# An attention phase whose batches run into one another, with a new order of the steps of every head

## The chip, the cores and the metric

The kernel runs on one core of a Trainium2 chip. The metric is the device time of one execution in microseconds. Four engines compute: TensorE (PE: matmuls and transposes, written to PSUM), VectorE (DVE), ScalarE (ACT) and GpSimd (POOL). SyncE (SP) issues the copies (DMAs) here. Every engine takes its own instructions in the order in which they are written, and waits on semaphores for the others.

## What is computed

Three phases, one after the other, over 8 batches: a token phase (sine and cosine features times a matrix), an attention phase, and a mixture of experts. Only the second is changed. It works on 544 rows (512 tokens and 32 rows of text) of 192 numbers per batch:

```
x = layernorm(h)                                  # 544 x 192
q, k, v = x @ w_qkv[head]                         # 12 heads of 64
attn = softmax(q @ k.T / 8)                       # 544 x 544 per head
h = h + concat(attn @ v) @ w_o                    # summed over heads
```

Products keep more precision than one pass gives: an operand is split in a high part (written by ACT) and a low part (what is left, by DVE), and several products are summed.

## The kernel before

`attn_phase` writes the same list of steps for all engines, each engine in an order of its own. The steps of a head n:

- **S n i**, i = 0 to 4: the scores of one tile of queries (128 rows, the last 32) against all 544 keys. PE writes them to a score buffer (4 matmuls of 272 columns), DVE takes the negative maximum, ACT the exponential with its row sum. Then the score buffer is free.
- **T n i**, i = 0 to 5: transposes of the probabilities by PE to a bank (T 0 the last 32 rows, T 1 to 5 a column block each); ACT writes the high part, DVE the low one, and the bank is free. All T of a head wait for all five S of it.
- **PV n t**, t = 0 to 4: values times transposed probabilities, summed in `at_o`; after t = 4 ACT copies `at_o` to `at_o_s`.
- **Y n**: the output projection, tiles 0 to 3 to a score buffer, tile 4 to a bank. DVE adds tiles 0 and 1 to h, ACT scales tiles 2 to 4 and POOL adds those.
- **QK p m**: queries (m = 0) or keys (m = 1) of the pair p of heads, to a score buffer; high part by ACT, low part by DVE, then ten DMAs by SP put them into the stacked operands that the S of the pair wait for.

Once per batch: **V t** (t = 0 to 4), the values of all heads for one tile (10 matmuls of 384 columns, two copies by ACT, two subtractions by DVE), to `at_o` and the banks; **TR m**, transposes of the normalised rows of the next batch; **LS, LM, LA i**, its layer norm on DVE (sums, moments, apply). Between LM and LA POOL works out `rstd`; in POOL's program that stands between the additions of head 5 and those of head 6.

There are two score buffers and two banks. Each is taken in turn, so a user of a score buffer waits until the user two before it is read out. That is `wait_slot_free` and `wait_bank_free`.

`ATTN_STAGES` gives the order: for each engine a line of tokens for stages n that are even and one for odd. In stage n the token S stands for head n, T and P0, P1 for head n-1, p2 to p4 and Y for head n-2, Q for half a QK, E0 to E4 for what `extra_steps` puts there. Stages 0 to 13 make a batch: in stages 0 and 1 there is no head before, in 12 and 13 no S any more:

```
for n in range(NH + 2):
    for token in ATTN_STAGES[engine][n % 2].split():
        ...
        elif 0 <= head < NH:
            steps.append(...)
```

On every engine the batches are a loop (`Fori(0, NB)`) of that list, after a prologue with TR and QK 0 of batch 0.

Of the kernel before, what the change touches and what calls it, by code (L numbers as in the profile page):

```python
# [24 lines left out]
P = 128  # L25
# [22 lines left out]
class Tally:  # L48
# [11 lines left out]
    def wait(self, eng, it, k):  # L60

        eng.wait_ge(self.sem, it * self.per + (self.per + k))
# [238 lines left out]
def take_wait(eng, taken):  # L301
# [21 lines left out]
def attn_order(engine):  # L323


    steps = []
    for n in range(NH + 2):
        for token in ATTN_STAGES[engine][n % 2].split():
            name, i = token[0], int(token[1:] or 0)
            head = n - {"T": 1, "P": 1, "p": 2, "Y": 2}.get(name, 0)  # L330
            if name == "E":
                steps += extra_steps(n, i)
            elif name == "Q":
                if n // 2 + 1 < NP:
                    steps.append(("QK", n // 2 + 1, n % 2))
            elif 0 <= head < NH:
                steps.append(("Y", head) if name == "Y" else ("PV" if name in "pP" else name, head, i))
    return steps


def extra_steps(n, i):

    if n == 0:
        return [("V", i)]
    if n in (6, 7, 8):
        return [(("LS", "LM", "LA")[n - 6], i)]
    if n == 10 and i in (2, 3):
        return [("TR", i - 2)]  # L350
    if n == 11 and i in (2, 3):
        return [("QK", 0, i - 2)]
    return []


def attn_phase(nc, sem, h, aps):
# [5 lines left out]
    slot_of = {s: i for i, s in enumerate(x for x in steps if x[0] in ("TR", "QK", "S", "Y"))}  # L362
    bank_of = {s: i for i, s in enumerate(x for x in steps if x[0] in ("T", "Y"))}
    slot_users = list(slot_of)
    PRO = [("TR", 0), ("TR", 1), ("QK", 0, 0), ("QK", 0, 1)]
    qk_index = {s: i for i, s in enumerate(x for x in steps if x[0] == "QK")}
    NSLOT, NBANK = len(slot_of), len(bank_of)
    with ExitStack() as ctx:
# [43 lines left out]
        v_full = Tally(sem("at_v_full"), NTILE)  # L412
# [13 lines left out]
        pro_full = sem("at_pro_full")  # L426
        block = ctx.enter_context(nc.Block())

        def stack_count(p):

            return (p + 1) // 2 * STACK

        def pair_before(p):
            return (p - 1) % NP

        def full_wait(eng, it, step):
            if ahead(it):
                eng.wait_ge(pro_full, PRO.index(step) + 1)
            else:
                slot_full.wait(eng, it, slot_of[step] + 1)  # L440
# [10 lines left out]
        def slot_view(k, tq, width):  # L451
            return slots[k % 2][0:tq, :, 0:width]

        def v_halves(t):

            return [o_ps[:, a, :] for a in range(2)] if t % 2 == 0 else [banks[a][:, :] for a in range(2)]

        def wait_slot_free(eng, b, k):

            for back in range(1, NSLOT + 1):  # L460
                if (k - back) % NSLOT % 2 == k % 2:
                    break
            unit = slot_users[(k - back) % NSLOT]
            kind = unit[0]
            tally, count = {
                "TR": lambda: (tr_l, unit[1] + 1),
                "QK": lambda: (proj_l, qk_index[unit] + 1),
                "S": lambda: (exp_ok, unit[1] * NTILE + unit[2] + 1),
                "Y": lambda: (added, unit[1] + 1),
            }[kind]()  # L470
            if kind == "Y":
                scaled_ok.wait(eng, b, 2 * unit[1] + 1 - (scaled_ok.per if k < back else 0))
            tally.wait(eng, b, count - (tally.per if k < back else 0))

        def wait_bank_free(eng, b, k):
            prev = (k - 2) % NBANK
            unit = list(bank_of)[prev]
            if unit[0] == "T":
                ptr_l.wait(eng, b, unit[1] * 6 + unit[2] + 1 - (ptr_l.per if k < 2 else 0))
            else:  # L480
                scaled_ok.wait(eng, b, 2 * unit[1] + 2 - (scaled_ok.per if k < 2 else 0))

        @block.sync
        def _(sp):
            stacked[0].start(sp, STACK)
            stacked[1].start(sp)
# [4 lines left out]
            def stack(it, p):  # L491
# [3 lines left out]
                proj_l.wait(sp, it, qk_index[("QK", p, 0)] + 1)  # L495
# [5 lines left out]
                proj_h.wait(sp, it, qk_index[("QK", p, 1)] + 1)  # L501
# [4 lines left out]
            sp.wait_ge(zeros_ok, 4)  # L506
            stack(-1, 0)
            with sp.Fori(0, NB) as b:
                for p in [*range(1, NP), 0]:
                    stack(b, p)  # L510

            sp.wait_ge(stacked[0].sem, (NB + 1) * stacked[0].per)

        @block.gpsimd
        def _(pool):
# [14 lines left out]
            with pool.Fori(0, NB) as b:  # L530
                for n in range(NH):
                    if n == 6:
                        ln.scale(pool, b)
                    for t in range(2, NTILE):

                        pool_added.wait(pool, b, 3 * (n - 1) + t - 1)
                        if t != 3:
                            scaled_ok.wait(pool, b, 2 * n + 1 + t // 4)
                        take_wait(pool, ln.taken)
                        row = rows_of(h, b, t)  # L540
                        pool.tensor_tensor(row, scaled[0:TQ[t], n % 2, t - 2, :], row,  # L541
                                           ALU.add).then_inc(pool_added.sem, 1)

        @block.scalar
        def _(act):
            for s in (v_h, exp_ok, ptr_h, o_out, scaled_ok):
                s.start(act)
            tr_h.start(act, 2)
            proj_h.start(act, 2)
            act.wait_ge(ident_ok, 5)  # L550

            def run(order, b):
                for step in order:
                    kind = step[0]
                    if kind == "TR":
                        full_wait(act, b, step)
                        src = slots[slot_of[step] % 2][:, :, :].rearrange("p a n -> p (a n)")[:, 0:N]
                        act.activation((x1s if step[1] else x0h)[:, :], src, ACT.Copy).then_inc(tr_h.sem, 1)
                    elif kind == "V":
                        t = step[1]  # L560
                        v_full.wait(act, b, t + 1)
                        for a in range(2):
                            src = v_halves(t)[a][0:TQ[t], 0:6 * HD].rearrange("p (h n) -> p h n", n=HD)
                            last = act.activation(v_s[0:TQ[t], t, 6 * a:6 * a + 6, 0:HD], src, ACT.Copy)
                        last.then_inc(v_h.sem, 1)
                    elif kind == "QK":
                        p, m = step[1:]
                        full_wait(act, b, step)

                        if not ahead(b):  # L570
                            stacked[pair_before(p) % 2].wait(act, b, stack_count(pair_before(p)))
                        act.activation(qk_h[:, m, :].rearrange("p (a n) -> p a n", a=2), slot_view(slot_of[step], P, HALF),
                                       ACT.Copy, scale=(0.125 if m == 0 else 1.0)).then_inc(proj_h.sem, 1)
                    elif kind == "S":
                        n, i = step[1:]
                        tq = TQ[i]
                        max_ok.wait(act, b, n * NTILE + i + 1)
                        act.activation(prob[0:tq, n % 2, i, :].rearrange("p (a n) -> p a n", a=2),  # L578
                                       slot_view(slot_of[step], tq, HALF), ACT.Exp, bias=negmax[0:tq, n, i:i + 1],
                                       accum_out=rowsum[0:tq, n, i:i + 1]).then_inc(exp_ok.sem, 1)  # L580
                    elif kind == "T":
                        n, i = step[1:]
                        bank_full.wait(act, b, bank_of[step] + 1)
                        for dst, src in transposed(pt_h, bank_of[step], i):
                            last = act.activation(dst, src, ACT.Copy)  # L585
# [30 lines left out]
            run(PRO[2:], -1)  # L616
# [3 lines left out]
            with act.Fori(0, NB) as b:  # L620
# [771 lines left out]
```

## Time and profile before

| | us |
|---|---|
| median of 3 runs | 2632.05 (2631.26 to 2632.74) |
| the profiled execution, its own time | 2633.86 |
| its span | 2632.1 |
| PE busy in it | 2463.6 (94%) |
| DVE busy, ACT busy | 1775.5, 1479.1 |
| one batch of attention, 1094.4 to 1255.7 us | 161.3, PE busy 150.6, DVE 112.7, ACT 114.5 |

The span runs from the first to the last instruction; 1.8 us of the execution's own time lie outside it. Matmuls are pipelined and their ends are modelled, so that a busy PE is not a PE at its best pace: where pace matters, the starts of its instructions are to be compared.

### The profile page before, as it was taken

The page shows a single profiled execution, that of the slowest core. Times are in us where ns is not written, and L with a number is a line of the kernel's source. Part 1 is how long each engine was busy: PE and PEld are TensorE (multiplying, and loading weights), DVE is VectorE, ACT ScalarE, POOL GpSimd, SP SyncE. Part 2 cuts the span into 40 slices and gives each one's busy share as a digit, 9 for nine tenths or more (in the row PEclk, how much of TensorE's full clock was granted, in tenths as well). Part 3 has the DMA queues.
Part 4 walks back from the last instruction along what each step waited for, and adds up shares of the span by engine and source line. Part 5 has one row for each costly group of instructions (what it writes and reads, how often), then busy time and mean ns, then how long its engine had stood idle before and what let it go on. Part 6 is the DMA issues. An engine that isn't in the chain of part 4 may idle for free. (4 is left out here: it accounts for less than half of the span.)

```text
span 2632.1 us, 50631 instructions
## 1 busy us (share of the span) xinstructions
PE 2463.6 (94%) x16424; PEld 2228.4 (85%) x16424; DVE 1775.5 (67%) x3345; ACT 1479.1 (56%) x3125; POOL 238.1 (9%) x371
## 2 busy tenths in 40 slices
PE   8999999977989999899999989999789999999999
PEld 8999999976878878788887878878668988898888
DVE  8988888855767767577676767767664355435543
ACT  4444444425767767677676767767564354435442
POOL 0000000000111111111111110111210011001000
PEclk9999999998999999999999999999989999999999
DMA  3000000012212222121221212122310000000000
GB/s 120 20 20 20 16 20 20 8 54 65 57 44 56 53 52 65 44 64 45 57 52 44 65 44 65 44 57 60 96 47 7 6 0 6 6 6 0 6 6 6
DMA packets 52332, 100.43 MB, mean 38 GB/s; under 512 B 9264, under 2 KB 13872, under 8 KB 50864
## 3 DMA queue, kind: packets, MB, share of 16 engines
q1 hardware_dynamic: 52144, 98.11, 14.4%
q8 instruction: 95, 1.56, 0.3%
q14 instruction: 93, 0.76, 0.1%
HBM read 26.49 MB, written 3.34 MB: 11 GB/s over the span
## 5 line engine op out<-in xcount | busy, mean ns | idle before, releaser
L228 PE MATMUL tok_acc<-tok_w,tok_feat 128*128 128x192 f32 x3456 | 565.5, 327 | 10.5 <-ACT tok_feat L183 10.5
L228 PEld LDWEIGHTS tok_acc<-tok_w,tok_feat 128*128 128x128 f32 x3456 | 564.0, 191 | 11.7 <-issue 10.5
L673 DVE TENSOR_REDUCE at_negmax<-at_slot 128x1 f32<-128x544 f32 (+1 forms) x480 | 341.8, 712 | 149.4 <-PE at_slot L781 148.2
L680 DVE TENSOR_TENSOR at_pt_l<-at_bank,at_pt_h 128x512 fp32r<-128x512 f32 (+3 forms) x672 | 364.0, 554 | 77.4 <-ACT at_pt_h L585 67.0
L578 ACT ACTIVATE at_prob<-at_slot,at_negmax 128x544 f32<-128x544 f32 (+1 forms) x480 | 341.5, 711 | 129.8 <-DVE at_negmax L673 128.7
L585 ACT ACTIVATE at_pt_h<-at_bank 128x512 fp32r<-128x512 f32 (+3 forms) x672 | 317.8, 488 | 116.0 <-PE at_bank L802 98.5
L802 PE MATMUL at_bank<-at_ident,at_prob 128*128 128x128 f32 (+1 forms) x1920 | 294.0, 275 | 31.4 <-DVE at_pt_l L680 29.0
L802 PEld LDWEIGHTS at_bank<-at_ident,at_prob 128*128 128x128 f32 (+1 forms) x1920 | 205.1, 131 | 71.4 <-issue 62.8
L541 POOL TENSOR_TENSOR h<-at_scaled,h 128x192 f32 (+1 forms) x288 | 162.7, 593 | 1132.9 <-ACT at_scaled L605 1132.9
L779 PE MATMUL at_slot<-at_k_s,at_q_s 128*128 128x272 f32 (+1 forms) x960 | 225.6, 317 | 22.5 <-issue 16.4
L183 ACT ACTIVATE tok_feat<-tok_turn 128x1024 f32<-128x1024 f32 x96 | 101.6, 1058 | 233.4 <-PE tok_acc L228 215.2
L814 PE MATMUL at_o<-at_pt_h,at_v_s 128*128 128x272 f32 x960 | 211.2, 301 | 0.0
L156 DVE SCALAR_TENSOR_TENSOR tok_turn<-tok_x,tok_freq,tok_whole 128x512 f32<-128x512 f32 x240 | 169.7, 748 | 46.4 <-ACT tok_feat L186 25.4
L781 PE MATMUL at_slot<-at_k_l,at_q_z 128*128 128x272 f32 (+1 forms) x960 | 199.5, 289 | 0.0
L814 PE MATMUL at_o<-at_pt_l,at_v_s 128*128 128x272 f32 x960 | 198.6, 288 | 0.0
L779 PEld LDWEIGHTS at_slot<-at_k_s,at_q_s 128*128 128x128 f32 (+1 forms) x960 | 133.9, 174 | 64.7 <-issue 37.1
L828 PE MATMUL at_slot<-at_wo,at_o_s 128*128 128x192 f32 x768 | 142.9, 329 | 11.1 <-ACT at_o_s L589 6.4
L814 PEld LDWEIGHTS at_o<-at_pt_h,at_v_s 128*128 128x128 f32 x960 | 148.6, 189 | 1.9
L814 PEld LDWEIGHTS at_o<-at_pt_l,at_v_s 128*128 128x128 f32 x960 | 150.3, 188 | 0.0
L781 PEld LDWEIGHTS at_slot<-at_k_l,at_q_z 128*128 128x128 f32 (+1 forms) x960 | 142.4, 174 | 3.0
L828 PEld LDWEIGHTS at_slot<-at_wo,at_o_s 128*128 128x128 f32 x768 | 122.5, 190 | 16.4 <-issue 8.0
L1208 DVE TENSOR_TENSOR ff_y<-ff_slot,ff_b 128x192 f32<-128x192 f32 x64 | 19.9, 353 | 172.3 <-PE ff_slot L1317 172.3
(181 smaller groups left out, 4300.7 us busy)
## 6 DMA issues: line engine op xcount, KB each, us to landing
at_k_s<-at_qk_h SPq DMA_DIRECT2D x196, 136.0 KB, 2.4
at_q_s<-at_qk_h SPq DMA_DIRECT2D x98, 136.0 KB, 2.3
at_q_s<-at_q_l SPq DMA_DIRECT2D x98, 136.0 KB, 2.4
at_q_z<-at_qk_h SPq DMA_DIRECT2D x98, 136.0 KB, 2.4
tok_x<-in_x_dram SPq DMA_DIRECT2D x40, 256.0 KB, 2.7
tok_w<-in_w_tok_dram SPq DMA_DIRECT2D x4, 1152.0 KB, 9.7
out_dram<-h SPq DMA_DIRECT2D x8, 384.0 KB, 2.7
at_prob<-in_w_qkv_dram SPq DMA_DIRECT2D x2, 1152.0 KB, 6.6
```

The costliest lines, as they stand in the source:

```text
L156: dve.scalar_tensor_tensor(turn[:, s, jj, :], x[:, c, :], freq[:, j:j + 1], whole[:, jj, :], ALU.mult, ALU.subtract).then_inc(turn_ok.sem, 1)
L228: last = pe.matmul(acc[t][:, 0:D], feat[:, s, kind, jj, t * P:(t + 1) * P], w[:, k, :], start=(k == 0), stop=(k == NKU - 1))
L541: pool.tensor_tensor(row, scaled[0:TQ[t], n % 2, t - 2, :], row, ALU.add).then_inc(pool_added.sem, 1)
L578: act.activation(prob[0:tq, n % 2, i, :].rearrange("p (a n) -> p a n", a=2), slot_view(slot_of[step], tq, HALF), ACT.Exp, bias=negmax[0:tq ...
L585: last = act.activation(dst, src, ACT.Copy)
L673: dve.tensor_reduce(negmax[0:tq, n, i:i + 1], slot_view(slot_of[step], tq, HALF), AXXY, ALU.max, negate=True).then_inc(max_ok.sem, 1)
L680: last = dve.tensor_tensor(dst, src, high.bitcast(F32), ALU.subtract)
L779: pe.matmul(slot[0:tq, a, 0:HALF], q_s[:, par, e, q], k_s[:, par, e, k], start=True, stop=False)
L781: last = pe.matmul(slot[0:tq, a, 0:HALF], q_z[:, par, e, q], k_l[:, par, k], start=False, stop=True)
L802: last = pe.transpose(bank[0:kw, t * P:(t + 1) * P], prob[:, n % 2, t, (i - 1) * P:(i - 1) * P + kw], ident[:, :])
L814: last = pe.matmul(o_ps[:, a, 0:HALF], v_s[:, t, n, :], pt[:, t, a * HALF:(a + 1) * HALF], start=(t == 0 and pt is pt_h), stop=(t == NTILE ...
L828: last = pe.matmul(dst, o_s[:, rows], wo[:, n, :], start=True, stop=True)
```

## The change

The list of a batch now has 12 stages and begins with stage 2: 2 to 11, then 0 and 1, which belong to the next batch as far as their S, V and QK go. The T, PV and Y of heads 10 and 11 stand in these same stages 0 and 1. Each step carries its turn: 0 for this batch, 1 for the next.

```diff
-    for n in range(NH + 2):
-        for token in ATTN_STAGES[engine][n % 2].split():
+    for n in [*range(2, NH), 0, 1]:
+        following = 1 if n < 2 else 0
+        for token in ATTN_STAGES[engine][n if n < 2 else 2 + n % 2].split():
             name, i = token[0], int(token[1:] or 0)
             head = n - {"T": 1, "P": 1, "p": 2, "Y": 2}.get(name, 0)
+            turn = following - (head < 0)
+            head %= NH
...
-    if n == 0:
-        return [("V", i)]
+    if n == 1:
+        return [(1, ("V", i))]
```

The order of every stage is new. One line of PE's:

```diff
-    "tensor": ("S0 p2 p3 E0 p4 S1 T0 T1 S2 T2 E1 Q T3 E2 S3 P0 T4 Y E3 S4 T5 E4 P1",
...
+        "S0 E0 T1 E1 S1 p2 T2 p3 p4 S2 T0 S3 T3 T4 S4 P0 P1 E2 T5 Q E3 Y E4",
```

V goes to score buffers, no longer to `at_o` and the banks. It stands in stage 1. A token D there makes a place with nothing in it, so that the two score buffers change roles once more:

```diff
-    slot_of = {s: i for i, s in enumerate(x for x in steps if x[0] in ("TR", "QK", "S", "Y"))}
+    slot_at = places(steps, "TR", "QK", "S", "V", "Y", "N")
```

The loop has 7 turns. Before it stands the part of the list with turn 1 alone, for batch 0; after it the part with turn 0 alone, for batch 7. TR, QK and the layer norm of a batch after the last are gone. All engines but POOL and SP have this form (POOL and SP have a loop of 7 and a rest too):

```diff
-            with pe.Fori(0, NB) as b:
+            run(steps[:pro], -1, 1)
+            pe.wait_ge(w_lo, 2)
+            pe.wait_ge(zeros_ok, 4)
+            run(steps[pro:], -1, 1)
+            pe.wait_ge(w_in[2], 16)
+            with pe.Fori(0, NB - 1) as b:
                 run(steps, b)
+            run(steps, NB - 1, 0)
```

How the instructions stand, at three places. First PE at the end of the loop, before the change: the last PV of head 11, its Y, and the branch back, behind which the first S of the next batch stands.

```order
L814 MATMUL at_o<-at_pt_h,at_v_s 128x272 x2
L814 MATMUL at_o<-at_pt_l,at_v_s 128x272 x2
L62 REGISTER_ALU
L828 MATMUL at_slot<-at_wo,at_o_s 128x192 x4
L62 REGISTER_ALU
L828 MATMUL at_bank<-at_wo,at_o_s 32x192
L838 REGISTER_ALU
L838 COMPARE_AND_BRANCH
```

The same engine and place after the change: S 0 3 of the next batch, PV 11 0 and 1 around Y 10, and T of head 11. Lines 856 and 858 are the scores, 870 and 875 the transposes, 890 PV, 904 Y, 843 QK and 832 V.

```order
L856 MATMUL at_slot<-at_k_s,at_q_s 128x272 x2
L858 MATMUL at_slot<-at_k_l,at_q_z 128x272 x2
L63 REGISTER_ALU
L870 MATMUL at_bank<-at_ident,at_prob 128x32 x4
L870 MATMUL at_bank<-at_ident,at_prob 32x32
L63 REGISTER_ALU
L875 MATMUL at_bank<-at_ident,at_prob 128x128 x4
L63 REGISTER_ALU
L843 MATMUL at_slot<-at_x0h,at_w0h 128x272 x2
```

The tail of a batch, which stood alone, has moved between the scores of the next one; the branch comes after Y 11 as before, but stage 1 with its V lies ahead of it.

Second, ACT at the head of its loop, before the change (the exponential of S 0 0 follows the table):

```order
L620 UNCONDITIONAL_BRANCH
L620 ISA
L578 ACT_TABLE_LOAD
L578 ACTIVATE at_prob,at_rowsum<-at_slot,at_negmax 128x544
L62 ISA
L564 ACTIVATE at_v_s<-at_o 128x6x64 x2
```

And after it (the copy for T 1 1, then the exponential of S 2 0):

```order
L705 UNCONDITIONAL_BRANCH
L705 ISA
L663 ACTIVATE at_pt_h<-at_bank 128x512
L63 ISA
L656 ACTIVATE at_prob,at_rowsum<-at_slot,at_negmax 128x544
```

The table load has moved ahead of the loop, to the first exponential of the prologue.

Third, DVE at the turn from stage 7 to 8, before the change: the last LM, two maxima (S 8 0 and S 8 1), the first LA.

```order
L268 BN_AGGR at_mv<-at_stats 32x2
L62 REGISTER_ALU
L673 TENSOR_REDUCE at_negmax<-at_slot 128x1
L62 REGISTER_ALU
L673 TENSOR_REDUCE at_negmax<-at_slot 128x1
L62 ISA
L282 TENSOR_SCALAR at_hn<-h,at_mv,at_rstd 128x192
```

After it: the last steps of stage 7, Y 5 (line 778) and, behind one maximum (S 8 0), the first LA.

```order
L757 TENSOR_REDUCE at_negmax<-at_slot 32x1
L63 REGISTER_ALU
L764 TENSOR_TENSOR at_pt_l<-at_bank,at_pt_h 32x512
L63 REGISTER_ALU
L778 SCALAR_TENSOR_TENSOR h<-at_slot,at_rinv,h 128x192 x2
L63 REGISTER_ALU
L757 TENSOR_REDUCE at_negmax<-at_slot 128x1
L63 ISA
L285 TENSOR_SCALAR at_hn<-h,at_mv,at_rstd 128x192
L285 ISA
```

Y 5 has moved to the end of stage 7, and LA one maximum forward.

## Rows read from the trace of the kernel before

**Rows 1.** Waits of PE, 600 to 1890 us: us in total, times, longest.
```profile
PE at_bank L802 <- DVE at_pt_l L680: 28.1, 78, 1.0
PE at_slot L766 <- ACT at_prob L578: 22.7, 40, 1.1
```

**Rows 2.** Timeline of PE: S 0 0, S 2 0 (batch 0); S 2 0, Y 11 (batch 7).
```profile
611.73 0.82 PE L779 MATMUL at_slot<-at_k_s,at_q_s 128*128 128x272 f32 x2 [5.57 <-DMA at_k_s<-at_qk_h]
...
636.75 0.49 PE L779 MATMUL at_slot<-at_k_s,at_q_s 128*128 128x272 f32 x2
...
1760.65 0.49 PE L779 MATMUL at_slot<-at_k_s,at_q_s 128*128 128x272 f32 x2
...
1894.64 0.51 PE L828 MATMUL at_bank<-at_wo,at_o_s 128*32 128x192 f32 x2
```

**Rows 3.** Busy time per engine in windows, granted clock: a batch, two pairs, batch start.
```profile
1094.40:1255.70 161.30, 150.64 (x1081) 131.68 (x1081) 112.69 (x224) 114.48 (x277) 21.77 (x38) 0.99 0.23 54
...
1142.30:1165.70 23.40, 22.73 (x172) 20.11 (x171) 16.98 (x33) 17.85 (x45) 3.44 (x7) 1.00 0.26 62
...
1189.10:1213.40 24.30, 23.14 (x173) 20.17 (x172) 20.10 (x45) 17.93 (x45) 4.88 (x9) 1.00 0.25 59
...
1094.50:1097.90 3.40, 3.40 (x12) 3.40 (x13) 0.72 (x1) 2.09 (x3) 0.00 (x0) 0.50 0.04 10
```
The columns: window, its length, busy time (and instructions) of PE, PEld, DVE, ACT, POOL, then the granted clock, the DMA share and GB/s.

**Rows 4.** Timeline of PE and ACT from batch 4 to 5.
```profile
1251.38 1.54 PE L828 MATMUL at_slot<-at_wo,at_o_s 128*128 128x192 f32 x8 [0.81 <-ACT at_o_s L589]
1255.67 0.51 PE L779 MATMUL at_slot<-at_k_s,at_q_s 128*128 128x272 f32 x2 [2.31 <-issue]
1256.25 1.28 ACT L578 ACT_TABLE_LOAD   x1 [2.28 <-issue]
```

**Rows 5.** Timeline of PE: Y, S 4, T 5, PV 1; then S, PV, QK, PV.
```profile
1150.62 1.47 PE L828 MATMUL at_slot<-at_wo,at_o_s 128*128 128x192 f32 x8
...
1152.46 0.44 PE L779 MATMUL at_slot<-at_k_s,at_q_s 128*32 128x272 f32 x2
...
1153.16 0.60 PE L802 MATMUL at_bank<-at_ident,at_prob 128*32 128x128 f32 x4
1153.51 0.50 PE L814 MATMUL at_o<-at_pt_h,at_v_s 128*128 128x272 f32 x2
...
1154.11 0.41 PE L779 MATMUL at_slot<-at_k_s,at_q_s 128*128 128x272 f32 x2
...
1154.60 0.41 PE L814 MATMUL at_o<-at_pt_h,at_v_s 128*128 128x272 f32 x2
...
1155.61 0.41 PE L766 MATMUL at_slot<-at_x0h,at_w0h 128*128 128x272 f32 x2
...
1156.86 0.41 PE L814 MATMUL at_o<-at_pt_h,at_v_s 128*128 128x272 f32 x2
```

**Rows 6.** Groups of instructions by shape, 1100 to 1240 us.
```profile
L578 ACT ACTIVATE at_prob<-at_slot,at_negmax 128x544 f32<-128x544 f32 x47 | 33.6, 714 | 13.3 <-DVE at_negmax L673 13.1
L673 DVE TENSOR_REDUCE at_negmax<-at_slot 128x1 f32<-128x544 f32 x46 | 32.8, 713 | 11.5 <-PE at_slot L781 11.3
L680 DVE TENSOR_TENSOR at_pt_l<-at_bank,at_pt_h 128x512 fp32r<-128x512 f32 x44 | 30.2, 687 | 3.7 <-ACT at_pt_h L585 3.0
L585 ACT ACTIVATE at_pt_h<-at_bank 128x512 fp32r<-128x512 f32 x44 | 26.2, 596 | 6.1 <-PE at_bank L802 5.6
```
The columns: line, engine, operation, tiles and shapes, count, busy us and mean ns of one, idle time before them and what ended it.

**Rows 7.** Timeline, V 0 of batch 5 on ACT and DVE.
```profile
1258.25 0.86 ACT L564 ACTIVATE at_v_s<-at_o 128x384 fp32r<-128x384 f32 x2
...
1259.37 1.01 DVE L659 TENSOR_TENSOR at_v_s<-at_o,at_v_s 128x384 fp32r<-128x384 f32 x2
```

**Rows 8.** Timeline of POOL: additions of head 5, then rstd.
```profile
1188.26 1.68 POOL L541 TENSOR_TENSOR h<-at_scaled,h 128x192 f32 x3 [10.04 <-ACT at_scaled L605]
1190.49 0.24 POOL L274 TENSOR_SCALAR at_rstd<-at_mv 128x5 f32<-128x5 f32 x1 [0.55 <-DVE at_mv L268]
1190.81 1.19 POOL L276 TENSOR_TENSOR at_rstd<-at_rstd 128x5 f32<-128x5 f32 x1
```

More of the change, by code:

```diff
@@ L60, in wait @@
     def wait(self, eng, it, k):
[L62 removed]
+        if not ahead(it):
+            eng.wait_ge(self.sem, it * self.per + (self.per + k))
+        elif it * self.per + self.per + k > 0:
+            eng.wait_ge(self.sem, it * self.per + self.per + k)
 def tok_phase(nc, sem, h, aps):
@@ L334, in attn_order, with amounts, places @@
                 if n // 2 + 1 < NP:
-                    steps.append(("QK", n // 2 + 1, n % 2))
-            elif 0 <= head < NH:
-                steps.append(("Y", head) if name == "Y" else ("PV" if name in "pP" else name, head, i))
+                    steps.append((following, ("QK", n // 2 + 1, n % 2)))
+            elif name == "D":
+                if n == 1:
+                    steps.append((following, ("N",)))
+            else:
+                steps.append((turn, ("Y", head) if name == "Y" else ("PV" if name in "pP" else name, head, i)))
     return steps
 def extra_steps(n, i):
-    if n == 0:
-        return [("V", i)]
+    if n == 1:
+        return [(1, ("V", i))]
     if n in (6, 7, 8):
-        return [(("LS", "LM", "LA")[n - 6], i)]
+        return [(1, (("LS", "LM", "LA")[n - 6], i))]
     if n == 10 and i in (2, 3):
-        return [("TR", i - 2)]
+        return [(1, ("TR", i - 2))]
     if n == 11 and i in (2, 3):
-        return [("QK", 0, i - 2)]
+        return [(1, ("QK", 0, i - 2))]
     return []
+def amounts(order, table, only):
+    first, counts, last = 0, {}, None
+    for turn, step in order:
+        if step not in table:
+            continue
+        if only is None or turn == only:
+            counts[step], last = 1, step
+        elif last is None:
+            first += 1
+        else:
+            counts[last] += 1
+    return first, counts
+def places(order, *kinds):
+    own = [step for _, step in order if step[0] in kinds and (step[0] != "PV" or step[2] == NTILE - 1)]
+    return {step: i for i, step in enumerate(own)}
 def attn_phase(nc, sem, h, aps):
@@ L449, in transposed, with slot_view @@
             return [(dst[0:kw, i - 1, 0:NX], bank[0:kw, :])]
[L451 to L464, printed above, removed]
+        def slot_view(step, tq, width):
+            return slot(step)[0:tq, :, 0:width]
@@ new lines, in user_before, with wait_slot_free @@
+        def user_before(users, k, only):
+            for back in range(2, k + 1, 2):
+                unit = users[k - back]
+                if unit[0] != "N" and (only is None or turn_of[unit] == only):
+                    return unit, False
+            if only == 1:
+                return None, False
+            return next(x for x in users[len(users) - 2 + k % 2::-2] if x[0] != "N"), True
+        def wait_slot_free(eng, it, step, only):
+            unit, earlier = user_before(slot_users, slot_at[step], only)
+            if unit is None:
+                return
@@ L465, in wait_slot_free @@
             tally, count = {
                 "TR": lambda: (tr_l, unit[1] + 1),
[L467 to L477, printed above, removed]
+                "V": lambda: (v_l, v_low_at[unit] + 1),
@@ new lines, in wait_slot_free, with wait_bank_free @@
+                "QK": lambda: (proj_l, proj_low_at[unit] + 1),
+                "S": lambda: (exp_ok, exp_at[unit] + 1),
+                "Y": lambda: (added, added_at[unit] + 1),
+            }[unit[0]]()
+            if unit[0] == "Y":
+                scaled_ok.wait(eng, it, 2 * unit[1] + 1 - (scaled_ok.per if earlier else 0))
+            tally.wait(eng, it, count - (tally.per if earlier else 0))
+        def wait_bank_free(eng, it, step, only):
+            unit, earlier = user_before(bank_users, bank_of[step], only)
+            if unit is None:
+                return
@@ L533, in _ @@
                         ln.scale(pool, b)
[L534 to L542, printed above, removed]
+                    add(b, n)
@@ L544, in _, with run @@
+            for n in range(NH):
+                add(NB - 1, n)
         @block.scalar
         def _(act):
[L546 to L549, printed above, removed]
             act.wait_ge(ident_ok, 5)
-            def run(order, b):
-                for step in order:
+            def run(order, it, only=None):
+                (_, tr_n), (_, v_n), (_, proj_n), (_, exp_n), (_, high_n), (_, o_n) = (
+                    amounts(act_steps, t, only) for t in (tr_at, v_at, proj_at, exp_at, high_at, o_out_at))
+                for turn, step in order:
@@ L565, in run @@
-                        last.then_inc(v_h.sem, 1)
+                            last = act.activation(dst[:, a], src[:, a], ACT.Copy)
+                        last.then_inc(v_h.sem, v_n[step])
                     elif kind == "QK":
                         p, m = step[1:]
[L568 to L573, printed above, removed]
+                        slot_wait(act, it, step)
@@ L627, in _, with run @@
             ln.start(dve, True)
-            tr_l.start(dve, 2)
-            proj_l.start(dve, 2)
             dve.wait_ge(ident_ok, 5)
-            def run(order, b):
-                for step in order:
+            def run(order, it, only=None):
+                (_, tr_n), (_, v_n), (_, proj_n), (_, max_n), (_, low_n), (_, rinv_n) = (
+                    amounts(dve_steps, t, only) for t in (tr_low_at, v_low_at, proj_low_at, max_at, low_at, rinv_at))
+                for turn, step in order:
```

312 lines of the change are left out of this document (175 added, 137 removed), and 16 rows, old and new, of the table ATTN_STAGES.

## Prediction

> **What bounds the kernel now.** The windows come first. A batch of attention takes 161.3 us, in which PE is busy 150.6, DVE 112.7 and ACT 114.5 [rows 3]. PE is what the phase lasts, and the other two have a good fourth of their time free. From S 2 0 of batch 0 to that of batch 7 the timeline gives (1760.65 - 636.75) / 7 = 160.56 us a batch, and from the last of these to the end of Y 11 134.5 us [rows 2]. So the phase from the first S 2 0 on is 1123.9 + 134.5 = 1258.4 us, and that is what the change works on.
>
> A busy PE hides its own stalls, since matmuls overlap, so I take its pace from starts [rows 5]: S 0.49, PV 0.50, QK 1.25, T 0.35, Y with its tile in a bank 1.84. A step behind a transpose starts late: PV 1 took 0.60 to the next start. A head is 5 S + 5 PV + 6 T + QK + Y = 2.5 + 2.5 + 2.2 + 1.25 + 1.84 = 10.3 us, and with some six changes from transposes to products at 0.10 it is 10.9. A pair of heads would be 21.8 us. It takes 23.4 [rows 3], so 1.6 us of every pair is waiting. The waits name the places [rows 1]: transposes for the low parts of DVE (28.1 us over 78 times), QK for an exponential (22.7 us over 40 times).
>
> A batch without any stall would be 12 x 10.9 + V (five times 10 matmuls of 384 columns; 1.75 each by 384/272 of QK's 1.25) 8.75 + TR 1.5 = 141 us. It takes 160.6. Six pairs explain 9.6 us of the 19.6 lost; the other 10 are at the seam: the last PV waits for a low part, Y 11 for the copy of `at_o` (0.81 us), the loop's jump gives 2.31 us in which PE waits for nothing that the profile shows [rows 4], and at the start of batch 3 the granted clock is 0.50 (1.2 GHz instead of 2.4), where S 0 0 takes double time [rows 3]. At the start the S of head 0 have only V beside them.
>
> **The change, part by part.** No matmul of a whole batch is removed or added. What can be gained is the 19.6 us.
>
> *Steady heads.* A score buffer is bound for: S from its start to the end of its last matmul 0.65, maximum 0.71, exponential 0.71 and the read of its sum, together 0.80, and three handovers of 0.05: 2.32 us [rows 5, 6]. A bank: 0.60 + 0.59 + 0.68 + handovers = 2.0. QK: 2.9 (1.42 + 0.62 + 0.72). I put the new order of an even stage on PE's pace: S0 0, T1 0.52, S1 0.87, p2 1.46, T2 1.96, p3 2.31, p4 2.90, S2 3.40, T0 4.00, S3 4.39, T3 4.99, T4 5.42, S4 5.77, P0 6.36, P1 6.86, T5 7.36, Q 7.71, Y 9.07, end 10.91. Each second user of a buffer then comes after: S0 to S2 3.4, S1 to S3 3.5, S2 to S4 2.37, S3 to Q 3.3, Q to the next S0 3.2. All are above their chains. In the old order S1 to QK is 2.35 with two transposes of ACT and DVE between, and that is the wait of 22.7 us. I then walked ACT and DVE through their own new orders with the durations above, for an even and an odd stage. Two steps come late: T4 behind T0 in the even one and T5 behind T0 in the odd one, 0.1 us each. The pair comes to 22.0 us. The same walk over the old even stage puts its QK at 5.19 us behind S 0 where PE's starts say 5.1, so I trust it to about 0.1 a pair. ACT needs 17.9 and DVE 17.0 of these 22.0 [rows 3].
>
> *Seam.* Stages 0 and 1 with all tails, walked in the same way: a V holds its score buffer 1.92 + 0.86 + 1.01 + handovers = 3.9 us [rows 7], and the one two before it is 3.5 to 4.1 away with a T between. V3, S 1 2, S 1 3 and one T wait 0.57 us together. From S 0 0 to the end of Y 11 it is 2 x 10.9 + 8.75 + 0.6 = 31.1 us, the jump adds 2.45 (4.29 from Y 11 to the next start, less Y's own 1.84) [rows 4, 5]: 33.6. The copies of QK 1 1 are issued well within the 8 us before S 2 0: in the prologue it took 5.6 us [rows 2]. The waits for PV, Y and `at_o` are gone, since S and V lie between. ACT's table load of 1.28 us [rows 4] leaves the loop; were it still there, the first exponential would be behind by some 1.1 us.
>
> *The jump* is the place where a rule and a hope differ. PE and ACT stand still 2.31 and 2.28 us at the same place and for no semaphore [rows 4]. One could hope that filled queues hide it; I keep it, 7 x 2.45 = 17 us. The Trainium skill (Runtime: NRT & Kernel Launch, Instruction fetch mechanics) says that a taken branch to code outside the fetched window has to wait for a DMA of instructions before anything runs; by that it stays whatever the order around it, and the trace agrees. With the hope, the sum would be 17 us lower.
>
> *Layer norm of the next batch.* This is the part that gets worse. POOL reaches rstd only behind the additions of head 5. They start 2.4 us after Y 5 on PE, take 1.68, and rstd 1.5 more [rows 8]. Y 5 has moved to the end of stage 7, 1.84 us before S 8 0, so rstd is there at 0.6 + 1.7 + 1.5 = 3.85 us of stage 8, and LA 0 stands in DVE's queue at 1.4. DVE idles 2.4 us there, with S 8 1, T 7 1 and T 7 2 behind it, and all of LA (20.10 - 16.98 = 3.1 us of DVE [rows 3]) comes on top. Walked through, stage 8 ends 3.0 us late. Before, that pair was 0.9 longer than others. LS and LM: 0.3.
>
> *A batch after*: 33.6 + 5 x 22.0 + TR 1.5 + 3.0 + 0.3 = 148.4 us, 12.2 less than before. Seven of them give 85.
>
> *The last part.* From S 2 0 of batch 7: ten heads 110 less QK 0 and layer norm of a batch that is not there (2.7) = 107.3, then the tail of heads 10 and 11 alone: 10 us of PE and some 2.5 of waits for low parts and the copy of `at_o`. That is 119.8 for 134.5 before: 14.7 less.
>
> *The prologue.* S 0 0 is where it was, 611.7 [rows 2]. Then heads 0 and 1 of batch 0 run with V but with nothing between: S 0 2 and each second user after wait the full 2.32, S 0 4 waits for QK 1 0, V 1 to V 4 for one another at 3.9 per two. S 2 0 comes at some 641 instead of 636.75, and as PE works thinly, the clock of 1.2 GHz may last longer than before: up to 6 us more. I take 7 us loss (4 to 10).
>
> *Sum*: 85 + 14.7 - 7 = 93 less; 0.1 per pair for what the walk overlooks is 5. The profiled execution took 2633.9, so 2633.9 - 88 = 2546; it is 1.8 above the median of the runs, so **2544 us**.
>
> **The rivals.**
>
> *The order of the heads gives nothing.* The seam goes, but pairs stay at 23.4: a stall that is removed from QK comes back as a wait for low parts, of which there are more already [rows 1]. Against it stands the walk. It costs 46 pairs x 1.3 = 60: 2604 us. If half of it comes true, 2574.
>
> *The order is better than my walk.* The walk starts every instruction of DVE only after the whole duration of the one before. If these overlap a little, as the exponential and the read of its sum do, both late T may vanish, LA be half absorbed, and the prologue lose only 3: 2544 - 5 - 12 - 4 - 5 = 2518. With the jump hidden also, 2501.
>
> *Slower.* One mechanism: S 4 of each even stage is only 2.37 us behind S 2, on a chain of 2.32. ACT has the copy of `at_o_s` (0.61) and T 0 before the exponential of S 2, DVE has T 2 before its maximum. If both are late by a step, S 4, T 5, Q and Y slip by 0.6 + 0.7 = 1.3, and if that repeats in the odd stage, a head costs 1.3 more: 95 heads x 1.3 = 124, 2544 + 124 = 2668 us. It decides from 93 / 95 = 0.95 us a head. Against it, the walk has the maximum of S 2 done at 4.8 and ACT free for its exponential at 5.0, so that S 4 slips by 0.1 only.
>
> *No difference*: the seam's loss is kept because each engine has its own jump, and the heads gain nothing; that needs both of two mishaps.
>
> **How the numbers follow.** My forecast (2520 to 2572) has 0.62, the better order 0.12, the pairs that gain nothing or little (2572 to 2625) 0.20, no difference 0.02, slower 0.04. The range of 8 in 10 goes from 2512 to 2590: it holds the unknown prologue, the hope for a hidden LA, and the rival's half. A measurement of this kernel can tell some 0.2% (5 us) from no change. Faster 0.94, same 0.02, slower 0.04.
>
> **What the profile after would show.** Right: S 2 0 to S 2 0 148 us apart; pairs of 22.0; the jump of 2.3 us still there, and no clock of 0.50 behind it; PE waiting some 3 us in stage 8 for low parts, and DVE for `at_rstd` 2.4 us, seven times; waits of QK for exponentials nearly gone; S 2 0 of batch 0 at 641 to 647. Wrong: pairs of 23 and more with waits for low parts above 28 us, or waits of PE for V's low parts above 1 us a batch.

## The result, and the profile after

| | before | after |
|---|---|---|
| median, us | 2632.39 (2631.26 to 2633.03, 4 runs) | 2554.88 (2554.01 to 2557.86, 4 runs) |
| the profiled execution, and its span | 2633.86, 2632.1 | 2554.01, 2552.2 |

The ratio is 0.9708 [0.9696 to 0.972]: 77.5 us less where 88 were forecast, inside the range. The page of after, its head:

```profile
span 2552.2 us, 49877 instructions
...
PE 2421.5 (95%) x16394; PEld 2235.0 (88%) x16394; DVE 1772.3 (69%) x3321; ACT 1464.5 (57%) x3114; POOL 236.4 (9%) x369
```

Waits of PE in the attention phase, as [rows 1] (here 600 to 1825 us; the two lines of [rows 1] are for 600 to 1880 us, and up to 1890 the first is 29.0 us over 80 times), then those of DVE with a releaser on POOL (650 to 1690 us):

```profile
PE at_slot L856 <- issue: 18.5, 6, 3.4
PE at_bank L870 <- DVE at_pt_l L764: 11.3, 7, 1.6
PE at_slot L856 <- DMA at_k_s<-at_qk_h: 5.5, 1, 5.5
PE at_slot L856 <- ACT at_prob L656: 4.1, 5, 1.5
...
DVE at_hn L285 <- POOL at_rstd L279: 15.8, 7, 2.3
```

The 40 waits of QK for exponentials (22.7 us) are gone, and of the 78 of transposes for low parts (28.1 us) seven are left (11.3 us), all in stage 8. The large ones that remain are two forecast stalls, seven in stage 8 and six at the jump, and the one wait for copies in the prologue that was there before. The windows of after, as [rows 3]: from S 2 0 of batch 2 to that of batch 3, a pair of heads (stages 4 and 5), stage 8, and a low clock:

```profile
941.90:1092.30 150.40, 144.85 (x1081) 132.21 (x1081) 113.06 (x224) 112.60 (x276) 21.71 (x38) 0.99 0.24 57
965.40:987.40 22.00, 22.00 (x172) 20.26 (x171) 17.15 (x34) 17.95 (x46) 3.39 (x6) 1.00 0.28 66
1009.50:1022.80 13.30, 11.24 (x87) 10.14 (x86) 10.14 (x25) 8.97 (x24) 3.09 (x5) 1.00 0.01 2
942.80:946.20 3.40, 3.40 (x18) 3.40 (x17) 1.94 (x3) 1.52 (x4) 0.00 (x0) 0.50 0.01 5
```

The pair has the 172 matmuls of the one in [rows 3] and no idle time on PE; in stage 8 PE is idle for 2.1 us. The exact length of a stage I read from PE's starts: the first S of a stage to the first S of the next. From S 2 0 of batch 0 to that of batch 7, and the end:

```profile
642.67 0.51 PE L856 MATMUL at_slot<-at_k_s,at_q_s 128*128 128x272 f32 x2 [1.54 <-ACT at_prob L656]
...
1692.91 0.52 PE L856 MATMUL at_slot<-at_k_s,at_q_s 128*128 128x272 f32 x2
...
1814.23 0.51 PE L904 MATMUL at_bank<-at_wo,at_o_s 128*32 128x192 f32 x2
```

That is (1692.91 - 642.67) / 7 = 150.03 us a batch for 160.56 of before [rows 2], and 121.8 us for the last part (to 1814.74) for 134.5. The sum: 7 x 10.53 = 73.7 less, 12.7 less, and 5.9 more in the prologue, 80.5 us; the profiled executions differ by 79.9. Of the stages, a pair takes 21.98 (10.99 each), stage 8 13.28, stage 10 11.76, stage 11 12.25, stage 0 12.96, stage 1 21.5 to 22.0 with the jump behind it and 18.53 without it (the last time, when the loop ends). Between S 0 0 and S 2 0 of batch 3, PE waits for nothing but the jump.

The turn of the loop, on PE, ACT and DVE: Y 11, then S 2 0, the copy for T 1 1, the maximum of S 2 0:

```profile
938.42 0.51 PE L904 MATMUL at_bank<-at_wo,at_o_s 128*32 128x192 f32 x2
941.89 0.51 PE L856 MATMUL at_slot<-at_k_s,at_q_s 128*128 128x272 f32 x2 [2.96 <-issue]
...
943.30 0.60 ACT L663 ACTIVATE at_pt_h<-at_bank 128x512 fp32r<-128x512 f32 x1 [3.76 <-PE at_bank L875]
...
942.69 0.72 DVE L757 TENSOR_REDUCE at_negmax<-at_slot 128x1 f32<-128x544 f32 x1 [3.43 <-PE at_slot L858]
```

The table load of [rows 4] no longer stands there. Some 0.9 us after PE's start the clock is at 0.50 (the last window above); [rows 4] had 2.31 us without work, this has 2.96.

Stage 8 of batch 2 on DVE and POOL, as [rows 8]:

```profile
1010.32 0.72 DVE L757 TENSOR_REDUCE at_negmax<-at_slot 128x1 f32<-128x544 f32 x1 [0.40 <-PE at_slot L858]
1013.30 0.60 DVE L285 TENSOR_SCALAR at_hn<-h,at_mv,at_rstd 128x192 f32 x2 [2.26 <-POOL at_rstd L279]
...
1010.09 1.69 POOL L611 TENSOR_TENSOR h<-at_scaled,h 128x192 f32 x3 [9.31 <-ACT at_scaled L683]
1011.76 0.23 POOL L277 TENSOR_SCALAR at_rstd<-at_mv 128x5 f32<-128x5 f32 x1
1012.07 1.20 POOL L279 TENSOR_TENSOR at_rstd<-at_rstd 128x5 f32<-128x5 f32 x1
```

POOL works without a gap from the arrival of Y 5 to rstd; DVE stands 2.26 us behind one maximum, and PE's T 7 2 behind DVE.

### The profile page after: what moved, and what is told of

Read it like the earlier page. It is cut to its first block and busy times, and to the rows that moved or that the text cites. A ratio compares the mean times of both kernels' runs of the same rounds, so it can differ in the third digit from the quotient of the medians.

```text
span 2552.2 us, 49877 instructions
## 1 busy us (share of the span) xinstructions
PE 2421.5 (95%) x16394; PEld 2235.0 (88%) x16394; DVE 1772.3 (69%) x3321; ACT 1464.5 (57%) x3114; POOL 236.4 (9%) x369
## 5 line engine op out<-in xcount | busy, mean ns | idle before, releaser
L231 PEld LDWEIGHTS tok_acc<-tok_w,tok_feat 128*128 128x128 f32 x3456 | 563.4, 191 | 11.4 <-issue 10.2
L764 DVE TENSOR_TENSOR at_pt_l<-at_bank,at_pt_h 128x512 fp32r<-128x512 f32 (+3 forms) x672 | 358.4, 552 | 83.4 <-ACT at_pt_h L663 79.6
L875 PE MATMUL at_bank<-at_ident,at_prob 128*128 128x128 f32 (+1 forms) x1920 | 278.2, 275 | 4.1 <-ACT at_prob L656 3.2
L611 POOL TENSOR_TENSOR h<-at_scaled,h 128x192 f32 (+3 forms) x288 | 162.6, 593 | 1059.0 <-ACT at_scaled L683 957.5
L856 PE MATMUL at_slot<-at_k_s,at_q_s 128*128 128x272 f32 (+1 forms) x960 | 231.7, 323 | 30.0 <-issue 18.5
L875 PEld LDWEIGHTS at_bank<-at_ident,at_prob 128*128 128x128 f32 (+1 forms) x1920 | 217.4, 133 | 14.1 <-issue 8.7
L856 PEld LDWEIGHTS at_slot<-at_k_s,at_q_s 128*128 128x128 f32 (+1 forms) x960 | 139.1, 175 | 65.8 <-issue 40.6
L1194 ACT ACTIVATE ff_hid<-ff_slot,ff_b 128x256 f32<-128x256 f32 x192 | 73.6, 482 | 110.8 <-PE ff_slot L1320 110.8
```

The source lines that it names most:

```text
L231: last = pe.matmul(acc[t][:, 0:D], feat[:, s, kind, jj, t * P:(t + 1) * P], w[:, k, :], start=(k == 0), stop=(k == NKU - 1))
L764: last = dve.tensor_tensor(dst, src, high.bitcast(F32), ALU.subtract)
L856: pe.matmul(out[0:tq, a, 0:HALF], q_s[:, par, e, q], k_s[:, par, e, k], start=True, stop=False)
L875: last = pe.transpose(bank[0:kw, t * P:(t + 1) * P], prob[:, n % 2, t, (i - 1) * P:(i - 1) * P + kw], ident[:, :])
```

## The experiments

Every one starts from the changed kernel. Ratios are against the kernel before, measured beside it (medians 2632.4 to 2633.0). Line numbers are 3 higher in e2, e7 and e12.

| | median us | ratio |
|---|---|---|
| the change itself | 2554.88 | 0.9708 [0.9696 to 0.972] |
| e1 old order in stages 2 to 11 | 2656.79 | 1.0089 [1.0072 to 1.0106] |
| e7 old order in stages 2 to 10 | 2611.54 | 0.9918 [0.9902 to 0.9935] |
| e8 QK 0 1 some steps later | 2573.07 | 0.9773 [0.9757 to 0.979] |
| e2 seam taken apart | 2618.93 | 0.9944 [0.9927 to 0.996] |
| e12 seam apart, old order 2 to 11 | 2676.94 | 1.0169 [1.0152 to 1.0185] |
| e6 S 4 close behind S 2 | 2597.73 | 0.9866 [0.9849 to 0.9882] |
| e3 rstd ahead of head 5's additions | 2539.52 | 0.9636 [0.962 to 0.9652] |
| e4 loops written out | 2531.57 | 0.9618 [0.9602 to 0.9634] |
| e9 only PE's loop written out | 2547.2 | 0.9678 [0.9663 to 0.9694] |
| e5 e3 and e4 together | 2515.7 | 0.9554 [0.9538 to 0.957] |
| e10 e5 with QK 0 earlier | 2515.54 | 0.9557 [0.9544 to 0.9571] |

### What the order of the heads is worth: e1, e7, e8

e1 puts the three engines' old lines back in stages 2 to 11; stages 0 and 1 stay. PE's even line:

```diff
-        "S0 E0 T1 E1 S1 p2 T2 p3 p4 S2 T0 S3 T3 T4 S4 P0 P1 E2 T5 Q E3 Y E4",
+        "S0 p2 p3 E0 p4 S1 T0 T1 S2 T2 E1 Q T3 E2 S3 P0 T4 Y E3 S4 T5 E4 P1",
```

> The changed kernel with the old order of stages 2 to 11 (even and odd) on PE, ACT and DVE; seam, V in score buffers and loop stay new. If the order of the heads earns what the walk gave it (pairs of 23.4 us instead of 22.0 at four of five pairs, none at the pair with the layer norm, where the old order has no idle DVE): 5.6 us more per batch, 7 batches and a last part, about 2600 us. If the whole gain is the seam's: 2555.

Measured 2656.8, 57 us above what I expected. Waits of PE, 600 to 1900 us:

```profile
PE at_slot L856 <- DMA at_k_s<-at_qk_h: 36.0, 8, 5.5
PE at_bank L875 <- DVE at_pt_l L764: 19.9, 55, 1.0
```

S 0 0 of batch 2 on PE, and SP's last copies for it:

```profile
933.86 0.82 PE L856 MATMUL at_slot<-at_k_s,at_q_s 128*128 128x272 f32 x2 [4.36 <-DMA at_k_s<-at_qk_h]
...
929.68 2.39 SPq L572 DMA_DIRECT2D at_k_s<-at_qk_h  x4
```

The old order has QK 0 1 near the end of stage 11. Its copies used to be issued under stages 12 and 13. Now S 0 0 stands right behind stage 11 and waits 4.4 us for them, and stage 11 takes 18.1 us for 12.25. So e1 mixes two causes. e7 keeps the new line in stage 11 and the old ones in 2 to 10:

```diff
-        for token in ATTN_STAGES[engine][n if n < 2 else 2 + n % 2].split():
+        for token in ATTN_STAGES[engine][n if n < 2 else 4 if n == 11 else 2 + n % 2].split():
```

> As the run with the old order in stages 2 to 11, but stage 11 keeps the new line, so that QK 0 of the next batch stands as early as in the changed kernel. If that run was slow because S 0 0 waited for the copies of QK 0 1 (stage 11 of 18.1 us, 36 us of waits for the DMA): the wait is gone, and only what the order of the heads earns is left, 5.8 us a batch and 8 in the last part by the stages measured in that run: 49 us more than the changed kernel, about 2604. If the old order fits badly to the merged seam for another reason: near 2657.

Waits of PE, 600 to 1815 us:

```profile
PE at_bank L878 <- DVE at_pt_l L767: 16.6, 45, 1.0
PE at_slot L846 <- ACT at_prob L659: 13.9, 32, 0.7
```

Pairs take 23.4 again, with waits of the two kinds of [rows 1], and the wait for copies is left in the prologue alone. The order of the heads is worth 2611.5 - 2554.9 = 57 us. The other 45 us of e1 (2656.8 - 2611.5) come with the old line of stage 11, most of them by its late QK 0: 7 x 4.4 = 31 us of wait, and more of a low clock: in the phase it was at 0.50 for 58 us in e1 and 24 in e7. e8 tests the late QK 0 alone: the new order everywhere, but QK 0 1 (E3) a few steps later in stage 11:

```diff
-        "E0 S0 T1 E1 Q E2 p2 T2 S1 T3 E3 p3 p4 S2 T0 S3 E4 T4 T5 P0 S4 P1 Y",
+        "E0 S0 T1 E1 Q E2 p2 T2 S1 T3 p3 p4 S2 T0 S3 E4 T4 E3 T5 P0 S4 P1 Y",
```

> The changed kernel with one step moved on all three engines: QK 0 1 of the next batch stands behind T 4 of stage 11 (3.8 us before S 0 0) instead of behind T 3 (7.1 us before). If the seam carries only as long as copies that take 5.5 us land in time: S 0 0 waits 1.7 to 2.5 us for a DMA in each batch, 12 to 18 us in all and with it perhaps a lower clock, 2567 to 2580. If the copies are hidden anyway: 2555.

Waits of PE, 600 to 1815 us:

```profile
PE at_slot L856 <- DMA at_k_s<-at_qk_h: 14.4, 8, 5.5
```

The time is inside what was expected. The wait itself is shorter than expected, 1.3 us a batch and not 1.7 to 2.5 (14.4 less the 5.5 of the prologue, over seven). Stage 11 takes 14.0, so 1.75 x 7 = 12 us, and the rest is clock (stage 2 takes 13.6 where after had 12.6 at most). The changed order has next to no margin here: in after, the four copies of the keys for S 0 0 of batch 3 are issued from 1053.21 to 1055.08, the last one lands at 1057.52, and S 0 0 starts at 1057.77.

### What the seam is worth: e2, e12

e2 keeps the steps of stages 0 and 1 but writes first those that belong to the old batch, then those of the new:

```diff
-    return steps
+    seam = steps[whole:]
+    return steps[:whole] + [x for x in seam if x[0] == 0] + [x for x in seam if x[0] == 1]
```

> The changed kernel, but in stages 0 and 1 all steps of the old batch stand before all of the new one, on every engine, so that the batches do not run into one another; heads keep the new order. If running into one another hides the tail's waits (2.5 us) and those of S 0 and V without company (3 to 4 us): 6 us more per batch, 42 in all, about 2597 us. If the seam earns nothing and all comes from the order: 2555.

Waits of PE, 600 to 1900 us:

```profile
PE at_slot L859 <- ACT at_prob L659: 18.9, 18, 1.2
...
PE at_o L893 <- DVE at_pt_l L767: 6.1, 16, 0.5
```

Measured 2618.9: 64 us above the change, where 42 had been expected. Stages 11, 0 and 1 take 55.6 us together (25.34 + 9.77 + 20.5) and 46.8 after: 8.8 a batch, 62 for seven. The old tail's waits for low parts come back, and so do waits of S for exponentials, now that the S of head 0 stand without the tail between them. e12 does the same with the old order in stages 2 to 11, so what is left of the change is the form of the loop, V in score buffers, and the new lines of stages 0 and 1.

> The run with the separated seam (2618.9) with the old order of stages 2 to 11 as well: what remains of the change is V in score buffers, the lines of stages 0 and 1 and the loop of 7. If order and seam add up, apart from the copies of QK 0 that the tail covers again: pairs cost 1.4 more, 7 x 4.4 + 8 = 39 us more, about 2658, and above the kernel before by what V in score buffers costs without company (some 4 us a batch). If this is the kernel before in all that matters: 2633.

2676.9, 44 us above the kernel before. The order is worth 58 us here (2676.9 - 2618.9), as it was 57 with the seam merged; the seam is worth 65 with the old order (2676.9 - 2611.5; that kernel has the new stage 11) and 64 with the new one. So the two add, as long as QK 0 is early: against e1, where it is late, the seam is worth only 20 (2676.9 - 2656.8). The 44 are a price, and the trace of batch 4 shows for what:

```profile
1277.24 0.52 PE L859 MATMUL at_slot<-at_k_s,at_q_s 128*128 128x272 f32 x2 [1.13 <-ACT at_prob L659]
...
1279.66 0.82 PE L846 MATMUL at_slot<-at_x0h,at_w0h 128*128 128x272 f32 x2 [0.95 <-ACT at_prob L659]
...
1283.84 0.61 PE L835 MATMUL at_slot<-at_w0h,at_x0h 128*128 128x384 f32 x2 [0.64 <-DVE at_q_l L753]
...
1288.02 0.52 PE L859 MATMUL at_slot<-at_k_s,at_q_s 128*128 128x272 f32 x2 [1.22 <-ACT at_prob L659]
...
1306.42 0.39 PE L859 MATMUL at_slot<-at_k_s,at_q_s 128*128 128x272 f32 x1 [3.89 <-issue]
```

From S 0 0 to S 2 0 it was 22.8 us in the kernel before (1255.67 to 1278.51) and is 31.6 in e12 (1274.82 to 1306.42). Of the 8.8 more, 3.9 are the jump, which was behind Y 11 before and now stands between V's stage and stage 2; 3.9 are four waits, of S 0 2, a QK and S 1 1 for exponentials and of V 0 for a low part of QK; about 1.1 is a stretch at a clock of 0.50 (stage 0 takes 10.88 with one and 9.79 without). No V waits for the V two before it, so of the 8.8 us only the 0.6 of V 0 come from the score buffers of V. What costs more is that V has left stage 0, where it stood between the S of head 0, and nothing stands there in its place. Merged, that price is not paid, since the tail of heads 10 and 11 fills the place.

### Whether the slower rival was close: e6

PE alone issues S 4 before T 3 and T 4 in even stages, 1.6 us behind S 2 and no longer 2.4:

```diff
-        "S0 E0 T1 E1 S1 p2 T2 p3 p4 S2 T0 S3 T3 T4 S4 P0 P1 E2 T5 Q E3 Y E4",
+        "S0 E0 T1 E1 S1 p2 T2 p3 p4 S2 T0 S3 S4 T3 T4 P0 P1 E2 T5 Q E3 Y E4",
```

> The changed kernel, but in even stages PE writes S 4 before T 3 and T 4, 1.6 us behind S 2 instead of 2.4; ACT and DVE keep their order. If the distance between two users of a score buffer (a chain of 2.3 us) is what the new order earns by: S 4 waits 0.9 us in each even stage and T 3 and T 5 slip behind it, some 0.95 us for each of 39 even stages, 37 us, about 2592. If there is slack in the chain: 2555.

Waits of PE, 600 to 1815 us:

```profile
PE at_slot L856 <- ACT at_prob L656: 27.0, 42, 1.5
```

S 2, S 3 and S 4 in stage 4, on PE:

```profile
983.18 0.41 PE L856 MATMUL at_slot<-at_k_s,at_q_s 128*128 128x272 f32 x2
...
984.16 0.52 PE L856 MATMUL at_slot<-at_k_s,at_q_s 128*128 128x272 f32 x2
...
985.50 0.44 PE L856 MATMUL at_slot<-at_k_s,at_q_s 128*32 128x272 f32 x2 [0.57 <-ACT at_prob L656]
```

S 4 starts 2.32 us behind S 2, which is the chain that I had worked out, to the hundredth, and even stages take 11.96 us for 10.98. In the changed order S 4 comes 2.39 behind S 2 (968.93 to 971.32 in after) with no wait. The whole costs 43 us (37 expected). So the chain that the rival rests on is real; its two late steps do not occur in the changed order.

### The stall of stage 8: e3

POOL works out rstd ahead of the additions of head 5 and not behind them:

```diff
-                    if n == 6:
+                    if n == 5:
                         ln.scale(pool, b)
```

> The changed kernel with one line moved: POOL works out rstd before it adds head 5, not behind it. If DVE's idle 2.3 us in stage 8 comes from POOL standing behind Y 5: idle time gone, stage 8 some 11.6 us instead of 13.3, 1.7 us less per batch, about 2543 us. If stage 8 is long because of the applications' own work on DVE: within 2 us of 2555.

```profile
1004.17 0.24 POOL L277 TENSOR_SCALAR at_rstd<-at_mv 128x5 f32<-128x5 f32 x1 [5.74 <-DVE at_mv L271]
1004.49 1.19 POOL L279 TENSOR_TENSOR at_rstd<-at_rstd 128x5 f32<-128x5 f32 x1
```

15.4 us less by the medians, 13.8 by the profiled executions, of which 7 x 1.94 = 13.6 are stage 8. rstd is there some 2 us before the additions start (1007.73), the waits for it are gone, and stage 8 takes 11.34 for 13.28. LA's own 3.1 us of DVE cost PE 0.35 us. The clock gives nothing back here: it is at 0.50 for 24 us of the phase as in after, now all of it at the jumps.

### The jump: e4, e9, e5, e10

e4 writes out all five loops of the phase, with the same instructions in the same order:

```diff
-            with pe.Fori(0, NB - 1) as b:
+            for b in range(NB - 1):
```

> The changed kernel with the attention loops of all five engines written out seven times, so that no engine jumps between batches. If the 3.0 us behind Y 11 are the jump's and the stretch at a clock of 0.50 follows from it: 7 x (3.0 + 1.6) = 32 us less, about 2523. If the clock falls for another reason (the stall in stage 8): 21 less, 2534. If the time behind Y 11 is a wait for other engines and not the jump: 2555.

Stage 1 takes 18.53 us in every batch, so the jump cost 3.03 us six times. The low clock behind it is gone too; two stretches of 3.4 us are left, both in stage 8. But the gain is 23.3 us, not the 32 that were expected: there were six jumps and not seven, the two stretches stay, and stage 11 grew from 12.25 to 13.0 to 13.5 in four of the seven batches, 4 us in all. PE at S 0 0 of batch 2:

```profile
905.12 0.49 PE L856 MATMUL at_slot<-at_k_s,at_q_s 128*128 128x272 f32 x2 [1.22 <-issue]
...
899.22 2.53 SPq L572 DMA_DIRECT2D at_k_s<-at_qk_h  x4
```

And what the trace gives for the landing of these four copies:

```profile
DMA to landing us min/median/max: 2.4/2.6/3.9
```

The trace names no releaser for S 0 0, but its times do: the last copy is issued at 901.15 and lands at 905.03, and the weight load of S 0 0 starts at 905.09. In each of the four long batches that load starts 0.06 us behind the last landing, which comes 3.3 to 3.9 us after its issue; in the other three the last copy lands after 2.35 us and 0.3 us before S 0 0. e9 writes out PE's loop alone:

> The changed kernel with PE's loop written out alone; ACT, DVE, POOL and SP still jump. If the jump is each engine's own and PE's buffers hold little work: ACT is back 3.1 us behind Y 11, the first exponential ends 1.5 us later than PE wants it, so PE keeps 1 to 1.5 of the 3.0 us, 6 to 9 us in all, 2546 to 2549. If only PE's own jump counts: 18 us less, 2537, and less still where the clock stays up.

```profile
939.00 0.52 PE L856 MATMUL at_slot<-at_k_s,at_q_s 128*128 128x272 f32 x2
...
941.99 0.60 ACT L663 ACTIVATE at_pt_h<-at_bank 128x512 fp32r<-128x512 f32 x1 [2.30 <-PE at_bank L875]
```

PE runs straight on from Y 11 to S 2 0, but ACT stands still for 2.30 us (the trace puts this down to PE, whose transposes had ended 1.8 us before, at 940.21), and a little into stage 2 PE waits for it: 7.7 us of e4's 23.3 are gained. (Stage 11 is long in four batches here too, 13.4 to 13.7 us, with last copies that land after 3.7 to 4.0.) So PE and ACT each pay for a jump of their own, and one that is ahead of the other hides only part. e5 joins e3 and e4:

> The changed kernel with rstd before the additions of head 5 and all attention loops written out. If the two losses are separate: 2531.6 less 1.95 us for each of 7 stages 8, and the two short stretches of clock at 0.50 that followed that stall: about 2516. If the time of stage 8 comes back elsewhere: 2531.

Busy time of e5, 627 to 1780 us, columns as in [rows 3]:

```profile
627.00:1780.00 1153.00, 1136.18 (x8562) 1034.92 (x8562) 894.94 (x1761) 892.58 (x2191) 172.87 (x303) 1.00 0.24 57
```

39.2 us less than the change, 117 less than before, and the granted clock is 1.00 for the whole stretch. That is the sum of the two, 15.4 + 23.3 = 38.7. In the clock the two work only together: e3 alone left 24 us at 0.50, as much as in after, e4 alone 7, and both none. e10 adds an earlier QK 0, to give the copies of the first S more time:

```diff
-    if n == 11 and i in (2, 3):
-        return [(1, ("QK", 0, i - 2))]
+    if (n, i) in ((10, 4), (11, 2)):
+        return [(1, ("QK", 0, n - 10))]
```

> The version with rstd early and all loops written out, with QK 0 0 of the next batch at the end of stage 10 and QK 0 1 early in stage 11. If the 0.7 to 1.3 us that stage 11 is longer there in four batches (and 2.0 us at S 2 0 or S 0 0 elsewhere) is the landing of the copies of QK 0: stage 11 is 12.2 in every batch or shorter, 4 us less, about 2511. If it is something else, such as the fetch of instructions: 2515.7.

Waits of PE, 600 to 1915 us:

```profile
PE at_slot L843 <- DVE at_q_l L750: 5.4, 8, 1.7
```

Stage 11 takes 11.7 us in every batch, the copies land at least 0.9 us before S 0 0, and the irregular wait is gone, as it has to be if it was their landing. But QK 0 0 is now in stage 10, and there is a new small wait for a low part: stages 10 and 11 are 24.8 together in every batch, where e5 has 24.7 to 25.3 in four and 24.0 in three. The total did not move, against the 4 us expected.

## Why the prediction was right, point by point

- **A pair of heads**, forecast 22.0: 21.98. The rival in which the order gives nothing (2604) fell: e7 has just this case and takes 2611.5. The better rival (2518) fell too, and so did the slower one (2668). That one is said to decide from 93 / 95 = 0.95 us a head; the quotient is 0.98, and nothing hangs on it.
- **The seam**, forecast 33.6 from S 0 0 to S 2 0: 34.5 (12.96 + 21.56), and V's buffers did not hold it up. e2 shows why: without company the same steps cost 8.8 us more a batch. The 0.6 us of waits that the walk had among V, S and T did not come; without the jump the seam took 31.5 for 31.1.
- **The jump stays**: right, but 3.0 us and not 2.45, and six times and not seven, since the last turn falls through. 18 us for 17, a match by luck, as the two errors cancel. The Trainium skill (Runtime: NRT & Kernel Launch, Instruction fetch mechanics) has the rule that a taken branch to code outside the fetched window has to wait for a fetch of that code. The runs agree with it: loops written out took 3.03 us six times away, and e9 shows the stop on ACT with PE's loop written out. That it is the fetch of instructions that lasts so long is the page's; no run here separates it from another cost of the branch.
- **Stage 8**: DVE's idle time forecast as 2.4 us seven times, measured 15.8 / 7 = 2.26. The stage 2.3 us late, forecast 3.0: of LA's 3.1 us only 0.35 reached PE (e3), where my walk had added more.
- **Waits for the copies of QK 1 1**: none in the loop, as said. That QK 0's copies need attention the prediction did not say; the walk had no term for them, and the order leaves them just enough time: they land 0.2 us before S 0 0, and e8 shows what QK 0 1 some 3 us later costs.
- **The prologue**, S 2 0 forecast at 641 to 647 us: 642.7. The clock of 1.2 GHz did last longer, to 625 us for 617 before.
- **The last part**, 119.8: 121.8. The 2 us more are in the tail of heads 10 and 11.
- **The 5 us for what the walk overlooks** were not needed for the heads: pairs came out as walked. They stood in for errors elsewhere, which is luck.

**What was mis-sized** is the clock: it has no term in the sum of a batch, 148.4, and the signs of being right even had "no clock of 0.50 behind it". There were seven stretches of 3.4 us at a granted clock of 0.50 (1.2 GHz) in after, four right behind a jump and three right behind the stall of stage 8, where before had four in the phase. Two windows of batch 3, the stall and what followed it:

```profile
1163.10:1166.50 3.40, 1.77 (x17) 1.53 (x16) 2.85 (x6) 1.57 (x6) 0.52 (x1) 1.00 0.00 0
1168.10:1171.50 3.40, 3.40 (x17) 2.97 (x16) 2.88 (x8) 2.09 (x5) 0.00 (x0) 0.50 0.03 7
```

A stage with one takes 1.57 us more (12.56 for 10.99; 14.86 for 13.28): 11 us. A batch with a jump and no such stretch took 148.8, the forecast 148.4. 7 x 148.4 = 1038.8 against 1050.2 measured is 11.4 too few, the last part 2 too few, the prologue 1 and the overlooked 5 too many. That leaves 7.4 of the 8 us between the 2546 forecast for the profiled execution and 2554.0; without the two that were too many it would have been 13.4. What made the clock fall in some of the seams and stalls and not in others isn't settled; with neither jump nor stall (e5) it did not fall once between 627 and 1780 us.

The whole of it in measured steps: form of the loop, V moved to stage 1 and new stages 0 and 1 by themselves +44 (e12), merging the seam -65 (to e7), the order of stages 2 to 10 -57.

## What to carry to other kernels

Put the work of two batches that depend on nothing of each other side by side, and go through every producer that a former tail used to cover: copies above all, whose wait cost 31 us in e1. A step that moves leaves a gap where it stood: V did, and only the merged tail filled it (e12). When two users of a two-buffer ring are closer than the chain that frees a buffer (2.3 us here), the difference is paid each time. A short stall costs more than its length where the clock falls behind it, but taking one of two away need not give the clock back: the stall of stage 8 gone (e3), as much low clock stood at the jumps; both gone (e5), there was none, and the two gave 39 us in a phase of 1172.

## What was not expected of the hardware

- Between the same two points, Y 11 and the next start, the jump cost 2.45 us before and 3.0 after; PE stood still 2.31 and 2.96 us. ACT showed 2.30 in e9. What makes the difference is open.
- PE and ACT each have a jump of their own: PE's alone written out gave a third of e4's gain (e9).
- The last copy of the keys landed 2.35 us after its issue in three batches of e4 and 3.3 to 3.9 in four, with nothing changed in it; a schedule with no margin for that pays irregularly. Why it took longer is open.
- With a stall of 2.3 us in stage 8, three of seven batches had the clock at 0.50 for 3.4 us right after it.
